# Block loads addressed from a table in SBUF, dense weights in shares of two experts, and a reordered first stage, in a vision block with top-2 experts

## What was changed

The block table in DRAM now holds two products per block, the offset of its rows and that of its pair's weights in elements; it is loaded back to SBUF once, and SP reads both numbers of a round's blocks in one group. The addresses of the padding blocks are read four at a time. The dense weights are loaded in shares of two experts (four DMAs a quad and half become eight). In the first stage the turned rows go to `pv_bank` in place of `var_bank`, ScalarE's order is another, the ranking starts one step earlier (`ROUTE_START`), and the saves of the pair weights start four steps later, at every second step.

```diff
+    SAVE_START = 6
-        block_row = sb("block_row", [HALF_NB, 2], i32)
+        block_at = sb("block_at", [HALF_NB, 2, 2], i32)
+        block_places = sb("block_places", [1, 2 * NB], i32)
...
-        ROUTE_START = BATCH + 2
+        ROUTE_START = BATCH + 1
...
+        SHARES = E // 2
-        wb_loaded = [sem("wb_loaded0"), sem("wb_loaded1")]
+        wb_loaded = [sem(f"wb_loaded{c}") for c in range(2 * SHARES)]
...
                 for u in range(2, NQ):
                     load(u, u % 2)
-                    i = u - 2
+                    i, odd = divmod(u - SAVE_START, 2)
+                    if odd:
+                        continue
...
                 sp.wait_ge(table_vec, TABLE_VEC)
-                for c in range(PAIRS):
-                    at = sp.value_load(pad_at[0:1, c:c + 1], min_val=0, max_val=PAIRS * CAP)
-                    sp.dma_start(sorted_rows[bass.ds(at, P), :], pads[P * c:P * c + P, :]).then_inc(pads_saved, 16)
-                sp.dma_start(block_table.rearrange("o (p s) -> (o p) s", s=2), block_row[:, :]).then_inc(table_saved, 16)
+                sp.dma_start(block_table.rearrange("o (p s) -> (o p) s", s=4), block_at[:, :, :].rearrange("p s k -> p (s k)"))\
+                    .then_inc(table_saved, 16)
+                def places(row, max_val):
+                    _, values = nc.values_load_multi_w_load_instructions(
+                        row, engines=[mybir.EngineType.SP], min_val=0, max_val=max_val, skip_runtime_bounds_check_because=
+                        "counted on the chip from at most CAP rows in each pair's region")
+                    return values
+                for c0 in range(0, PAIRS, 4):
+                    for c, at in enumerate(places(pad_at[0:1, c0:c0 + 4], PAIRS * CAP * ROW), c0):
+                        sp.dma_start(rows_at(at), pads[P * c:P * c + P, :]).then_inc(pads_saved, 16)
+                sp.wait_ge(table_saved, 16)
+                sp.dma_start(block_places[:, :], block_table).then_inc(table_loaded, 16)
...
-                def spread_weights(u):
+                def spread_weights(c):
+                    u, e = c // SHARES, 2 * (c % SHARES)
                     sp.wait_ge(w_saved, 16 * SAVES * (u // BATCH + 1))
+                    wait(sp, weighted_ready, 2 * (c - 2 * SHARES) + 2)
                     for half in range(2):
-                        rows = w_rows[E * half:E * half + E, u, :, :].rearrange("e k n -> e (k n)")
-                        sp.dma_start(wb[u % 2][D * half:D * half + D, :, :],
-                                     rows.unsqueeze(0).to_broadcast([D, E, T])).then_inc(wb_loaded[u % 2], 16)
-
-                def load_block(b):
-                    s = b % SLOTS
-                    wait(sp, block_stored[s], 16 * (b // SLOTS))
-                    at = sp.value_load(block_table[0:1, b:b + 1], min_val=0, max_val=PAIRS * CAP_BLOCKS + PAIRS - 1)
-                    sp.dma_start(block_rows[s][:, :], sorted_rows[bass.ds(at * P, P), :]).then_inc(block_loaded[s], 16)
-                    weights = pair_weights[bass.ds(at // CAP_BLOCKS, 1), :, :].rearrange("c p h -> (c p) h")
-                    sp.dma_start(block_pair[s][:, :], weights).then_inc(block_loaded[s], 16)
+                        rows = w_rows[E * half + e:E * half + e + 2, u, :, :].rearrange("e k n -> e (k n)")
+                        sp.dma_start(wb[u % 2][D * half:D * half + D, e:e + 2, :],
+                                     rows.unsqueeze(0).to_broadcast([D, 2, T])).then_inc(wb_loaded[c % (2 * SHARES)], 16)
+
+                def load_group(k):
+                    for b in group(k):
+                        wait(sp, block_stored[b % SLOTS], 16 * (b // SLOTS))
...
+                    rows = places(pieces[:, :, 0], (PAIRS * CAP_BLOCKS + PAIRS - 1) * P * ROW)
+                    weights = places(pieces[:, :, 1], PAIRS * P * PAIR_COLS)
+                    for b, row, weight in zip(group(k), rows, weights):
+                        s = b % SLOTS
+                        sp.dma_start(block_rows[s][:, :], rows_at(row)).then_inc(block_loaded[s], 16)
+                        sp.dma_start(block_pair[s][:, :],
+                                     weights_flat[bass.ds(weight, P * PAIR_COLS)].rearrange("(p h) -> p h", h=PAIR_COLS))\
+                            .then_inc(block_loaded[s], 16)
...
-                spread_weights(0)
-                spread_weights(1)
+                for c in range(2):
+                    spread_weights(c)
                 save_weights(1)
-                sp.wait_ge(table_saved, 16)
+                sp.wait_ge(table_loaded, 16)
...
                 for k in range(AHEAD):
-                    for b in group(k):
-                        load_block(b)
+                    load_group(k)
+                for c in range(2, SHARES + 1):
+                    spread_weights(c)
                 for r in range(TURNS):
                     u, e = divmod(r, E)
-                    for b in group(r + AHEAD):
-                        load_block(b)
-                    if e == 3 and u > 0:
-                        if u + 1 < DENSE:
-                            sp.wait_ge(weighted_ready, E * u)
-                            spread_weights(u + 1)
+                    load_group(r + AHEAD)
+                    if e % 2 == 0 and r // 2 + SHARES + 1 < SHARES * DENSE:
+                        spread_weights(r // 2 + SHARES + 1)
+                    if e == 6 and u > 0:
                         sp.wait_ge(sum_ready, E * u)
...
                     def turn_rows():
                         pe.wait_ge(h1_ready, t)
-                        wait(pe, xnT_ready, last_quad(t + 1))
...
-                            last = nc.tensor.transpose(var_bank[0:C, n * P:n * P + P], h1_of(t - 1)[:, s:s + C], identity)
+                            last = nc.tensor.transpose(pv_bank[0:C, n * P:n * P + P], h1_of(t - 1)[:, s:s + C], identity)
...
                     def variance_taken():
-                        if not ln2:
-                            return
-                        if rows_of:
-                            pe.wait_ge(hT_taken, t)
-                        else:
+                        if ln2 and not rows_of:
                             pe.wait_ge(log2_ready, t - SPARSE)
...
# ScalarE, one step: the order of its work
-  exps(0); squares of ln1; exps(1, first half); copy of turned rows; exps(1, second half);
-  Ln of ln1; copy to xc1; Exp of ln1; normalize(1); take_probsT(0); exps(2); exps(3); normalize(2)
+  exps(0); squares of ln1; exps(1, first half); exps(1, second half); normalize(1);
+  Ln of ln1; Exp of ln1; take_probsT(0); copy of turned rows; exps(2); exps(3); normalize(2); copy to xc1
...
# VectorE, the table of blocks: steps 0 to 11 become 0 to 14 (two products per block, one per pad)
```

More of the change, by code:

```diff
@@ L50, in vit_block_program @@
     RAW = 2 * E + 2
-    NB = block_table.shape[1]
+    NB = block_table.shape[1] // 2
     TURNS = DENSE * E
@@ L166, in vit_block_program @@
         block_sum = sb("block_sum", [HALF_NB, 2])
-        block_row = sb("block_row", [HALF_NB, 2], i32)
+        block_number_of = sb("block_number_of", [HALF_NB, 2])
+        pair_of = sb("pair_of", [HALF_NB, 2])
+        block_at = sb("block_at", [HALF_NB, 2, 2], i32)
+        block_places = sb("block_places", [1, 2 * NB], i32)
         tok_bank = banks[0]
@@ L214, in vit_block_program @@
         table_vec = sem("table_vec")
-        table_saved, pads_saved = sem("table_saved"), sem("pads_saved")
+        table_saved, table_loaded, pads_saved = sem("table_saved"), sem("table_loaded"), sem("pads_saved")
         w_turned_ready = sem("w_turned_ready")
@@ L222, in vit_block_program @@
         ROW_WEIGHTS = 6
-        TABLE_VEC = 12
+        TABLE_VEC = 15
         def stages(t):
             return [0 <= t + d < NQ for d in (2, 1, 0, -1)]
-        ROUTE_START = BATCH + 2
+        ROUTE_START = BATCH + 1
         DENSE_START = SPARSE + BATCH + 1
@@ L343, in _ @@
                     load(u, u % 2)
-                    i = u - 2
+                    i, odd = divmod(u - SAVE_START, 2)
+                    if odd:
+                        continue
                     if i == 0:
                         sp.wait_ge(setup_vec, SETUP_ALL)
-                        sp.dma_start(sorted_rows[PAIRS * CAP:PAIRS * CAP + PAIRS * P, :], pads[PAIRS * P:2 * PAIRS * P, :])\
-                            .then_inc(pads_saved, 16)
                         sp.wait_ge(pair_bias_ready, 4 * (E - 1))
-                    if i < E - 1:
+                    if 0 <= i < E - 1:
                         save_pairs(i, FIRST_PAIR[i], slice(i + 1, E))
@@ L354, in _, with rows_at @@
                         save_pairs(E - 2, PAIRS, slice(E - 1, E))
+                        sp.dma_start(sorted_rows[PAIRS * CAP:PAIRS * CAP + PAIRS * P, :], pads[PAIRS * P:2 * PAIRS * P, :])\
+                            .then_inc(pads_saved, 16)
                 sp.wait_ge(table_vec, TABLE_VEC)
-                for c in range(PAIRS):
```

(62 more changed lines are left out.)

## The computation

```python
# x: (128, 3, 224, 224); 16x16 patches -> 196 tokens of D = 64, plus a class token: N = 197
h = concat(cls_tok, patches @ W.T + b)
a = layernorm(h)
h = h + softmax((a @ Wq.T) @ (a @ Wk.T).T * D**-0.5) @ a
xn = layernorm(h) * gamma + beta
top_vals, top_idx = top_k(xn @ Wr + br, 2)            # E = 8 experts
w_full = softmax(top_vals) spread over the 8 experts, zero elsewhere
for e in range(8):                                    # H = 128
    y += (gelu(xn @ W1[e] + b1[e]) @ W2[e] + b2[e]) * w_full[..., e]
h = h + y
```

## The kernel as it stood

| | before |
|---|---|
| median of 3 runs | 968.42 us (967.5 to 969.31) |
| the profiled execution: its time, and its span | 968.87 us, 967.0 us |
| busy over the span: PE, DVE, ACT, POOL | 75%, 65%, 56%, 44% |
| first stage, period of one step | 15.22 us |
| PE, DVE, ACT busy in 200 to 450 us | 227.07, 188.77, 155.54 us of 250 us, granted clock 1.00 |
| PE, DVE, ACT busy in 650 to 900 us | 172.17, 163.13, 144.31 us of 250 us, granted clock 0.86 |
| first turning of dense weights (L930); first block statistics (L1287) | 544.69 us; 579.44 us |
| idle of DVE before block statistics (L1287), 600 to 900 us, ended by the block's load | 76.7 us |
| GpSimd, scatter of one block (L1400) | 0.98 us, with 0.3 us before it |

### Its profile

The page is one execution under the profiler, slowest core; times in us unless marked ns, Lnnn a source line. Parts: engine busy times, 40 slices in busy tenths (PEclk is TensorE's granted clock), DMA queues, the critical chain, the costliest instruction groups (busy, mean ns, idle before and its releaser), DMA issues.

```text
span 967.0 us, 19001 instructions
## 1 busy us (share of the span) xinstructions
PE 728.8 (75%) x5538; PEld 442.7 (46%) x5538; DVE 628.2 (65%) x1980; ACT 537.8 (56%) x1654; POOL 424.0 (44%) x474
## 2 busy tenths in 40 slices
PE   5878998989899898989877107766868676666772
PEld 2445554655555554545545004434545344344441
DVE  1535667777777777778786305775857666575773
ACT  1446656565666657566665105664747565655562
POOL 0200000175665756667657600453535444453545
PEclk8889999999999999999996558997979797989896
DMA  9898544445354554535301283346465555646430
GB/s 362 164 228 221 211 143 164 171 146 212 117 215 138 192 177 152 199 132 211 120 11 39 42 166 91 103 105 160 113 155 123 144 134 135 145 126 157 109 96 28
DMA packets 97769, 141.50 MB, mean 146 GB/s; under 512 B 51571, under 2 KB 87539, under 8 KB 93683
## 3 DMA queue, kind: packets, MB, share of 16 engines
q1 hardware_dynamic: 85891, 129.29, 46.5%
q0 software_dynamic: 11776, 11.00, 3.9%
HBM read 123.60 MB, written 18.55 MB: 147 GB/s over the span
## 4 chain that ended last, share of the span: by engine, by line
PE 40%; SPq 36%; issue 10%; ACT 6%; DVE 4%; DMA 3%; POOL 1%; POOLq 0%; ACTq 0%; DVEq 0%
PE psum L455 13%; SPq L385 13%; SPq L388 9%; SPq L386 8%; PE psum L480 6%; PE psum L493 5%; PE psum L593 3%; ACT probs L749 2%; DMA xt<-x_in 2%; PE psum L468 2%; ACT stat L789 2%; SPq L360 2%; PE psum L527 2%; PE psum L529 2%; PE psum L504 2%
## 5 line engine op out<-in xcount | busy, mean ns | idle before, releaser
L1400 POOL DMA_INDIRECT out_sorted<-sorted_result,block_rows x176 | 172.6, 981 | 235.1 <-DVE sorted_result L1280 211.7
L1375 POOL DMA_INDIRECT sorted_rows<-rows_all,row_at x192 | 199.1, 1037 | 62.0 <-issue 60.4
L455 PE MATMUL psum<-xt,tok_w_sb 128*64 128x392 f32 x768 | 157.7, 522 | 13.6 <-DMA xt<-x_in 13.6
L656 PE MATMUL psum<-mats_sb,normed 128*128 128x128 f32 x176 | 36.1, 315 | 146.3 <-DVE normed L1297 146.2
L1387 POOL TENSOR_TENSOR h_store<-hidden_hi,hidden_lo 128x394 f32<-128x394 f32 x32 | 32.8, 1025 | 225.8 <-DVE hidden_lo L1239 172.1
L851 ACT ACTIVATE pair_gelu<-psum,block_pair 128x128 f32<-128x128 f32 x352 | 97.7, 374 | 48.8 <-PE psum L668 48.4
L740 ACT ACTIVATE probs<-psum,nmax 99x197 f32<-99x197 f32 x256 | 109.0, 433 | 26.3 <-DVE nmax L1141 25.6
L1287 DVE BATCH_NORM_STATS2 stats<-block_rows 128x6 f32<-128x64 f32 x176 | 38.7, 220 | 110.7 <-DMA block_pair<-pair_weights 110.7
L656 PEld LDWEIGHTS psum<-mats_sb,normed 128*128 128x128 f32 x176 | 20.2, 154 | 188.0 <-issue 188.0
L843 ACT COPY normed_T<-psum 128x256 f32<-128x256 f32 (+1 forms) x64 | 30.0, 469 | 129.8 <-PE psum L656 129.5
L480 PE MATMUL psum<-mats_sb,probs 99*99 99x99 f32 x512 | 69.6, 271 | 41.3 <-ACT probs L749 41.2
(11 more groups left out here) (181 smaller groups left out, 1630.8 us busy)
## 6 DMA issues: line engine op xcount, KB each, us to landing
xt<-x_in SPq DMA_DIRECT2D x31, 2352.0 KB
block_pair<-pair_weights SPq DMA_DIRECT2D x176, 129.5 KB, 2.1
wb<-w_rows SPq DMA_DIRECT2D x16, 788.0 KB, 10.0
block_rows<-sorted_rows SPq DMA_DIRECT2D x176, 34.0 KB, 1.7
sorted_rows<-rows_all,row_at POOLq DMA_INDIRECT x192
out_sorted<-sorted_result,block_rows POOLq DMA_INDIRECT x176, 2.5
xt<-x_in SPq DMA_DIRECT2D x3, 784.0 KB, 5.9
out_dense<-result SPq DMA_DIRECT2D x8, 197.0 KB, 10.2
```

Of the source, the lines that this page charges most:

```text
L455: last = nc.tensor.matmul(tok_bank[D * half:D * half + D, 0:2 * PATCHES], tok_w_sb[:, c, :], xt[p][:, c, half, :], start=(c == 0), stop=(c ...
L1375: nc.gpsimd.indirect_dma_start(sorted_rows, bass.IndirectOffsetOnAxis(row_at[:, u // BATCH, r:r + 1], 0), rows_all[:, u, m, :], None).then ...
L1400: nc.gpsimd.indirect_dma_start(out_sorted, bass.IndirectOffsetOnAxis(block_rows[s][:, ID:ID + 1].bitcast(u32), 0), sorted_result[s][:, :], ...
```

## On the chip

New time over old: 0.9102, so faster.

The changed kernel takes 881.65 us (median of 4 runs, 876.48 to 885.64) against 968.31 us (967.5 to 969.31) for the kernel before: ratio 0.9102, 95% interval 0.9053 to 0.915. It is 87 us faster.

The account below looks back on a forecast made before the run. The prediction took TensorE to bound the first stage and SP's block loads the second. From 968 us it took 31, 8, 61 and 12 us to reach 856 us, 8 times in 10 between 830 and 888 us.

Parts of the forecast that it names:

- First stage, forecast 31 us: TensorE's idle 1.4 us a step, waiting for ScalarE's normalizing: about 1.0 us back in some 31 steps, 31 us.
- Start, forecast 8 us: The 15.36 us wait for pixels at the start coincides with the pair-weight saves; moving them later gives 8 us back.
- Between the stages, forecast 12 us: First weight turning to first block: padding issues start a step earlier, fewer dense weights queue before the first blocks; 12 us.
- Second stage, forecast 61 us: SP's need falls to 3.9 to 4.4 us a round; rounds take 4.8 us, 0.9 us less over 68 rounds: 61 us.

## Review

### Why the prediction was right, and where it was off

The kernel became 87 us faster: 968.31 to 881.65 us. 856 us were forecast, with a range of 830 to 888 us, so the result lies near the range's slow end. The direction and the bounds of the kernel before held. What failed is the step by which SP would stop being the bound of the second stage: its cost was taken too small, and SP stayed the bound.

**The main cause** is that idle time went in two stages with two different bounds. In the first stage TensorE is the bound and waited once a step for ScalarE; in the second the sync engine (SP), which issues every load, is the bound, and its cost of a block fell from 1.86 to 1.50 us. With the block reads put back alone the kernel took 947.25 us, 65.6 us more; with the first stage's order and bank put back alone 905.67 us, 24.0 us more. Some 9 us at the start and 7 us between the stages come on top, and the dense weights' loads, split into shares of two experts, took 11.5 us back: with these weights loaded by whole quads the kernel took 870.2 us. This adds up to 94 us against the 87 us measured; the parts need not add exactly.

**First stage, forecast 31 us: 24 to 28 us.** TensorE's transposes waited about 1.3 us a step until ScalarE had done Ln, a copy and Exp before the normalizing. With the normalizing first, a step is 13.81 us in place of 15.21 us and has no gap left on TensorE. With ranking it is 14.6 us in place of 15.5 us: there VectorE's ranking (instructions of 1.0 and 1.7 us in front of what TensorE waits for) is now on the path, a new bound that the forecast didn't name; its round 1.0 us a step nearly covered it.

**Start, forecast 8 us: 8.6 us.** The pixels of the fourth quad landed 15.4 us after their issue, while the pair weights were saved; with the saves moved later the wait is gone (the quad begins at 44.38 us, not at 53.11 us). The last part of its embedding came 11.8 us earlier (63.60 to 51.85 us). In the kernel with the later saves but the first stage's order and bank as before it came at 54.96 us, so 8.6 us are the start's own and 3.1 us belong to the order and the bank.

**Between the stages, forecast 12 us: 18.5 us.** From the first turning of weights to the first block 34.75 us became 16.24 us. 11.3 us of it are the shares: with weights loaded by whole quads the gap was 27.5 us. The other 7 us are SP's stores of the 28 padding blocks (the pads), whose end at 551.6 us held up the saves of weights. The forecast put this on their earlier start and left out that they would also be issued faster, 0.79 us each in place of 1.28 us. With the ranking put back a step the gap stayed at 16.4 us and the kernel took 882.77 us, the same: the faster issue alone is enough. The earlier start alone might have been enough too: pads begun at 465.2 us and issued as slowly as before (35.84 us) would by this estimate end at 501 us, before the first turning at 506.59 us. That was not run.

**Second stage, forecast 61 us: 35.7 us. This is the step that was off.** The forecast took SP's cost of a block at 1.2 to 1.4 us and the additional weight loads at 0.5 us a round, so that SP would need 3.9 to 4.4 us and the other engines set the pace at 4.8 us. The additional weight loads were sized right: 48 issues of some 0.6 us in 64 rounds are 0.5 us a round. The block was not: it costs 1.50 us, 0.47 us for its share of two group reads and 1.03 us for two issues. With all of a share's two issues (1.24 us each second round) a round is 1.50 x 2.75 + 0.62 + 0.07 for the output = 4.8 us before any stall. Loads were issued from 520 to 842 us, 5.0 us for each of 64 rounds, as a few issues stood for 1.2 to 1.9 us where 0.33 or 0.60 us is usual and SP at times waited itself; with the drain behind the last load the stage came out at 5.2 us for each of 68 rounds.

So SP stayed the bound. Two runs show it from the other side. With 48 issues fewer (weights by whole quads) the second stage took 330.0 us in place of 351.9 us. That is 57.6 us less than before the change, close to the 61 us that the forecast hoped for with the shares. With every second group read left out it took 310.3 us, or 4.56 us a round, and the kernel 840.23 us. The 4.8 us that the forecast allowed the other engines was, if anything, too long.

A block's two values from SBUF cost 0.44 us, as much as one from DRAM did before (0.445 us), so the reads as such saved nothing. What the block gained over before is the bounds check and address arithmetic that went (some 0.4 us of 1.86 us). The reads' place made this possible: with the same groups read from DRAM, without a bounds check too, the kernel took 958.86 us, 77 us more, and most of the gain was gone.

A cost within the forecast's 1.2 to 1.4 us was perhaps within reach. Four pad addresses that lie side by side are read in 0.30 us, but the block table holds row and weight products in turn, and three values that lie two apart take 0.66 us. If spacing is the reason, two separate tables would take some 40 us off SP (an estimate: 0.36 us for each of 96 groups of three, 0.18 us for each of 32 groups of two) and bring a block to about 1.3 us. No run tried it.

**The rest of the difference.** The profiled execution is 5.2 us faster than the median, so the parts by profile add up to 92.3 us and not 87 us. The miss of 25.7 us is about 25 us in the second stage, less the 6.5 us more between the stages, plus about 1 us in the first stage and its start together, plus these 5.2 us, plus a remainder of 1 us. The misses went both ways: without the 6.5 us more between the stages the result would have been some 888 us, the range's slow end.

### What to carry to other kernels

Where one engine issues all loads with addresses from registers, its instruction time is a bound like any other: add up reads, checks, arithmetic and issues for one unit of work, from rows of the trace, and set the sum beside the busy time of the compute engines. Put tables of addresses into SBUF, store finished products in them, and try to lay the numbers that are read in one group side by side (four neighbours took 0.30 us here, three with gaps 0.66 us). Don't split loads further than the start needs: a split that helps the first use costs an issue at each later one, so splitting the first loads alone is worth a try (it wasn't tried here). In a software pipeline, order an off-path engine by who waits for each result, and look again after the fix: the next wait can stand in only some of the steps, here in those that rank.

### What the runs showed of the hardware

What SP pays for a register read depended on the place and, it seems, on how the group lies in memory. Alone a value took 0.27 us from SBUF and 0.445 us from DRAM (the pads and the blocks in the kernel before). In groups of three numbers that lie two apart it took 0.22 us a value from SBUF and 0.40 us from DRAM (656 and 1203 ns a group), and in groups of four neighbours in SBUF 0.07 us a value (298 ns a group). The Trainium skill, "Runtime: NRT & Kernel Launch", section "Instruction fetch mechanics", says that a register load costs about 200 ns even in bulk. The trace agrees for the spaced groups in SBUF (0.22 us); it has twice as much for DRAM and a third as much for neighbours. The Trainium skill, "DMA: Bandwidth & Descriptors", section "Latency and other measured facts", gives such a load a floor of about 600 ns. The rows here differ (262 ns the shortest from SBUF, 436 ns from DRAM), and the measurement decides.

The end of the first stage varies from one execution to the next, together with the moment at which TensorE's granted clock falls. Where the pipeline drains, the clock goes from full speed to half (2.4 to 1.2 GHz; granted clock 1.00 and 0.50). Here is the window from 460 to 480 us, first of the changed kernel, then of the one with half the reads left out, whose first stages are the same (columns: window, its length, then busy us of PE, PEld, DVE, ACT and POOL with instructions, the granted clock, DMA share and GB/s):

```profile
460.00:480.00 20.00, 15.65 (x122) 10.24 (x120) 17.02 (x52) 13.33 (x45) 13.74 (x15) 1.00 0.21 46
```

```profile
460.00:480.00 20.00, 17.36 (x98) 10.94 (x97) 15.54 (x47) 13.44 (x44) 13.75 (x15) 0.76 0.22 48
```

In the 20 us before, both ran 120 matmuls at the full clock, with TensorE busy for 17.7 us. Then one keeps the full clock until 480 us (122 matmuls) and the other doesn't (98 matmuls; from 480 to 506 us its granted clock is 0.50), and its first turning comes 4.5 us later, at 511.06 against 506.59 us. In five executions with this first stage it lay between 504.97 and 511.06 us. The runs of the changed kernel spread over 9 us; that this is a part of that spread is likely, but it was not isolated.
